# A graph block with top-2 experts: seven tiles kept in SBUF, the second bias on TensorE, scaling and high halves on ScalarE, and a 40-column one-hot

## The chip, the cores and the metric

The kernel runs on one core of a Trainium2 chip. The metric is the device time of one execution in microseconds; a profiled execution has a span beside it, from its first to its last instruction.

## What is computed

x has 6250 nodes of 256 values, and there are 106250 edges sorted by destination. Matrix products are split into half-precision high and low parts where the kernel wants more than 16 bits.

```python
xn = layernorm(x)
nb = segment_sum(edge_weight[:, None] * xn[src], dst)          # neighbours
g = leaky_relu(xn @ W1.T + b1 + (nb + nb * xn) @ W2.T + b2, 0.2)
q, k, v = split(xn @ Wqkv)                                      # 8 heads of 32
mix = layernorm(linear_attention(softmax(q, -1), softmax(k, 0), v) @ Wout) * gamma
x = x + g / max(norm(g), 1e-12) + mix
t = layernorm(x)
p = softmax(t @ Wr + br); w, e = top_k(p, 2); w = w / w.sum()
h = layernorm(t)                                                # ln_g, ln_b per expert
x = x + sum_k w[k] * (gelu(h_e @ ffn_W1[e[k]] + ffn_b1) @ ffn_W2[e[k]] + ffn_b2[e[k]])
```

## The kernel before, in words

Each engine has a program of its own; they meet at semaphores. Nodes come in 49 tiles of 128 (called nodes 0 to 48 here), edges in 52 iterations of 16 groups of 128.

**Edges.** GpSimd gathers rows of the normalised nodes, 16 indirect DMAs an iteration (`gathers`, line 687). VectorE makes one-hot matrices of W columns per group of 512 edges, a mask and then its product with the high and the low part of the weights (`hots`, lines 1181 and 1186, 8 x W = 512 columns at a time). TensorE multiplies (`edges`, 96 matmuls an iteration), and VectorE adds the window into `acc` (`adds`, line 1201), which also writes the indices of the next iteration (line 1172). The width W must hold the span of destinations of 512 edges; otherwise a flag sends all edges through a general path.

**Stages.** After a setup there are four context iterations (keys and values of 12 tiles each, with one edge iteration). Then come the nodes: node n takes edge iteration n + 5. Nodes 0 to 7 also prepare the weights of expert n (split into halves and stored to DRAM, `expert_low`, `expert_store`, then the next expert's load). From node 9 on, each node also carries one expert tile j = n - 9: 256 rows of one expert that have already been routed. The expert of a tile is picked at run time by `select`. Nodes 47 and 48 have no edges left. After node 48 the last tiles, 41 to 55, run alone ("post" in the code).

**One node with a tile, per engine.** TensorE: edges, transposes of the tile's rows (`tile_T`, line 1831, into bank 5), transposes of the last node's normalised row and of the new node, logits, q, then the up stage in four parts of 12 matmuls between the node's own products, the mix, edges, the down stage of the tile before (`tile_down`), which adds into bank 5. `tile_T` waits until the tile before has left bank 5. VectorE: `adds`, `split_x` (the high half as a cast, line 1404, and the low half, line 1406), `router_top`, `node_front`, `router_slots` (the row to be sent to the expert is normalised in line 1355), softmax, `select`, `node_back` with line 1307 (the node's result), 1317 (its normalisation) and 1319 (its statistics), `adds`, the low halves `low_h` (line 1412) and between them `tile_y` (line 1430), which reads bank 5, scales it and adds the expert's second bias. ScalarE: exponentials, gelu (line 859), high halves (line 869), square roots (line 924), then `gated` (line 890): two scaled copies of y into a buffer, and the copy of the transposed row (line 947).

**Results.** A tile's 256 results are added to the output rows by two indirect DMAs of GpSimd (`tile_out`, line 716). As two tiles can hit the same row, `tile_out` waits on `s_add` until the tile before has landed. In the loop there is one node's scatter of router rows (`scatters`, line 698) after the fourth gather of an iteration, and, from edge iteration 35 on, one `tile_out` between the two halves of gathers, for tile i - 17. The first 18 tiles (NSTORE) are written to a table in DRAM instead (`y_store`) and come back by `y_back` into 12 buffers that are free late. The order at the end is written out by hand in TAIL: the router scatters of nodes 45 to 48 stand between tile scatters, then come the late tiles 37 to 55.

**SyncE's queue** issues in order, per node: the next rows, the tile's weights (`tile_w1`, 1 MB), the store of the node, the tile's rows (`tile_rows`, which waits for the router scatters), the second weights (`tile_w2`, 1 MB) and, behind a wait for line 1430, the broadcast bias (line 493, 128 KB). After the loop it issues eight pad writes (line 590) and the post tiles' loads.

Of the kernel before, what the change touches and what calls it, by code (L numbers as in the profile page):

```python
# [4 lines left out]
F32 = mybir.dt.float32  # L5
# [8 lines left out]
P = 128  # L14
N = 6250
D = 256
# [11 lines left out]
W = 64  # L28
# [27 lines left out]
NSTORE = 18  # L56
ADD0 = 48
TAIL = ([("slots", 45), ("tile", 0), ("tile", 1), ("tile", 35), ("slots", 46), ("tile", 2), ("tile", 3), ("tile", 36), ("slots", 47),
         ("tile", 4), ("tile", 5), ("slots", 48)] + [("tile", j) for j in range(6, NSTORE)])


def program(nc, x, src, dst, edge_weight, gnn_W1, gnn_b1, gnn_W2, gnn_b2, Wqkv, Wout, gamma,
# [29 lines left out]
def whole(nc, part, xn_table, xn16_table, slots, ytab, wtab1, wtab2, x, src, dst, edge_weight, gnn_W1, gnn_b1,  # L92
# [15 lines left out]
    def cut(at, n, dt=F32):  # L108
# [121 lines left out]
    b2b = cut(9744, 2 * D).rearrange("p (h d) -> p h d", h=2)  # L230
    y = cut(10256, 2 * D).rearrange("p (a d) -> p a d", a=2)
# [31 lines left out]
    late += [view.bitcast(F32).rearrange("p (a d) -> p a d", a=2)  # L263
             for view in (xin[:, 0:2, :].rearrange("p b d -> p (b d)"), hot[0][:, :, :, :].rearrange("p k t w -> p (k t w)"),
                          hot[1][:, :, :, :].rearrange("p k t w -> p (k t w)"))]

    back = [view.rearrange("p (a d) -> p a d", a=2)
            for view in (wkv[:, 0, :, :].rearrange("p c n -> p (c n)").bitcast(F32),
# [133 lines left out]
    def _(sp):  # L402
# [75 lines left out]
        def tile_w2(j, h=0, e=None):  # L478
# [1521 lines left out]
```

## Time and profile before

| what | us |
|---|---|
| median of 3 runs (1873.47 to 1880.05) | 1875.21 |
| the profiled execution | 1881.28 |
| its span | 1879.5 |
| TensorE busy | 1451.6 (77%) |
| VectorE busy | 1243.9 (66%) |
| GpSimd busy | 1162.0 (62%) |
| ScalarE busy | 811.0 (43%) |
| mean granted TensorE clock | 0.82 |

In the profile PE is TensorE, PEld its weight loads, DVE VectorE, ACT ScalarE, POOL GpSimd and SP SyncE; a q behind a name is the engine's queue. L1430 is line 1430 of the kernel. A row of a timeline gives the start, the duration, the engine, the line, output<-inputs, the number of like instructions merged, and in brackets the idle time before it with what ended it.

### The profile page before, as it was taken

To read this page: it belongs to the slowest core of one execution; us is meant where nothing else is said; L and a number is where in the kernel's file an instruction comes from. 1 tells how busy PE (TensorE), PEld (TensorE's weight loads), DVE (VectorE), ACT (ScalarE), POOL (GpSimd) and SP (SyncE) were. 2 spreads that over 40 slices of the span, in tenths; PEclk is the share of its full clock that TensorE was granted. 3 is DMA by queue.
4 is the path that set the end of the run, shared out by engine and by line. 5 is a ranking of instruction groups with operands and counts; after the bars stand their busy time and mean duration, and the time that the engine had idled before them with its cause. 6 is when DMAs were issued, how large, how long until landed. Compare 5 with 4: busy or idle time off the path is not lost. (4 is left out here: it accounts for less than half of the span.)

```text
span 1879.5 us, 43537 instructions
## 1 busy us (share of the span) xinstructions
PE 1451.6 (77%) x13365; PEld 1208.8 (64%) x13365; DVE 1243.9 (66%) x4093; ACT 811.0 (43%) x1713; POOL 1162.0 (62%) x1080
## 2 busy tenths in 40 slices
PE   2349968777788889988999889978988866899600
PEld 1226746666677778777777767767777655789600
DVE  6965556777788777788778777877777654444200
ACT  1424413334355455545555545544544443556300
POOL 1436677777777677767777777777777533223344
PEclk9869976666788888888888888888878878999855
DMA  6554437778667666667666676766667566988533
GB/s 214 203 171 146 140 106 258 249 253 282 200 199 228 223 210 207 206 214 225 214 205 209 199 218 191 210 194 201 204 188 217 164 158 181 292 252 256 136 42 36
DMA packets 177999, 371.24 MB, mean 198 GB/s; under 512 B 26288, under 2 KB 129386, under 8 KB 161558
## 3 DMA queue, kind: packets, MB, share of 16 engines
q1 hardware_dynamic: 112852, 230.51, 37.7%
q0 software_dynamic: 61344, 137.20, 27.4%
q10 hardware_dynamic: 3746, 2.83, 0.5%
q8 instruction: 28, 0.46, 0.1%
q14 instruction: 29, 0.24, 0.0%
HBM read 299.14 MB, written 71.30 MB: 197 GB/s over the span
## 5 line engine op out<-in xcount | busy, mean ns | idle before, releaser
L687 POOL DMA_INDIRECT got<-xn_table,idx x832 | 845.6, 1016 | 348.2 <-issue 237.0
L1587 PE MATMUL bank<-arena,stage 128*128 128x256 f16 x1968 | 289.8, 306 | 0.1
L1587 PE MATMUL bank<-hot,got 128*128 128x64 f16 x4992 | 193.8, 199 | 88.4 <-DMA got<-xn_table,idx 82.0
L1587 PEld LDWEIGHTS bank<-arena,stage 128*128 128x128 f16 x1968 | 219.9, 113 | 60.5 <-issue 11.0
L1587 PEld LDWEIGHTS bank<-hot,got 128*128 128x128 f16 x4992 | 180.1, 102 | 107.7 <-DMA got<-xn_table,idx 92.8
L1587 PE MATMUL bank<-stage,arena 128*128 128x256 f16 x1968 | 223.2, 274 | 8.0 <-DMA stage<-w_table 8.0
L1587 PEld LDWEIGHTS bank<-stage,arena 128*128 128x128 f16 x1968 | 190.7, 98 | 30.8 <-issue 8.2
L859 ACT ACTIVATE arena<-bank,dabT 128x256 f32<-128x256 f32 x328 | 133.9, 472 | 57.3 <-PE bank L1587 56.5
L1186 DVE TENSOR_TENSOR hot<-mask,wT 128x512 f16<-128x512 f16 x210 | 144.4, 692 | 1.0
L698 POOL DMA_INDIRECT slots<-row,slot x98 | 103.1, 1052 | 32.1 <-issue 29.6
L924 ACT ACTIVATE sd<-mv,eps 128x1 f32<-128x1 f32 (+1 forms) x147 | 42.5, 289 | 185.3 <-DVE mv L1313 145.6
L1412 DVE TENSOR_TENSOR arena<-arena 128x512 f16<-128x512 f32 x164 | 106.4, 690 | 0.0
L1831 PE MATMUL bank<-ident,arena 128*128 128x128 f32 x224 | 48.9, 358 | 62.7 <-DVE arena L1430 38.9
L1587 PE MATMUL bank<-wqkv,nT 128*128 128x256 f32 (+1 forms) x196 | 96.5, 644 | 0.5 <-ACT nT L899 0.5
L869 ACT ACTIVATE arena<-arena 128x512 f16<-128x512 f32 x164 | 92.9, 613 | 3.2 <-PE bank L1587 1.7
L716 POOL DMA_INDIRECT out_dram<-xin,dabT x40 | 67.8, 1696 | 22.5 <-issue 9.7
L1201 DVE TENSOR_TENSOR acc<-acc,bank 128x128 f32 x208 | 59.7, 287 | 26.1 <-issue 8.6
L1831 PEld LDWEIGHTS bank<-ident,arena 128*128 128x128 f32 x224 | 32.8, 181 | 67.7 <-DMA arena<-slots 33.1
L1181 DVE TENSOR_TENSOR mask<-iota,dstT 128x512 f16<-128x512 f16 x105 | 72.4, 689 | 2.6
L1587 PE MATMUL bank<-wkv,xT 128*128 128x512 f16 (+1 forms) x294 | 73.4, 387 | 0.3 <-ACT xT L818 0.3
L1587 PE MATMUL bank<-w1T,nT 128*128 128x256 f32 (+1 forms) x196 | 61.1, 440 | 12.9 <-DVE base L1364 12.9
L904 ACT ACTIVATE eq<-qs 128x256 f32<-128x256 f32 (+1 forms) x49 | 20.4, 417 | 115.5 <-DVE qs L1257 115.5
(293 smaller groups left out, 2976.4 us busy)
## 6 DMA issues: line engine op xcount, KB each, us to landing
stage<-w_table SPq DMA_DIRECT2D x96, 1024.0 KB, 6.8
stage<-in_L_ffn_W_dram SPq DMA_DIRECT2D x16, 1024.0 KB, 11.6
w_table<-arena SPq DMA_DIRECT2D x16, 1024.0 KB
arena<-w_table SPq DMA_DIRECT2D x16, 1024.0 KB, 6.2
arena<-slots SPq DMA_DIRECT2D x56, 260.0 KB, 3.5
got<-xn_table,idx POOLq DMA_INDIRECT x832
arena<-in_L_ffn_b_dram SPq DMA_DIRECT2D x56, 128.0 KB, 6.1
acc<-in_x_dram SPq DMA_DIRECT2D x6, 1024.0 KB, 16.1
```

The costliest lines, as they stand in the source:

```text
L687: pool.indirect_dma_start(out=got[h][:, k, :], out_offset=None, in_=xn16_table[:, :], in_offset=bass.IndirectOffsetOnAxis(ap=idx[h][:, k:k ...
L698: pool.indirect_dma_start(out=slots[:, :], out_offset=bass.IndirectOffsetOnAxis(ap=slot[0:rows, k:k + 1], axis=0), in_=row[0:rows, :], in_ ...
L716: pool.indirect_dma_start(out=out[:, :], out_offset=bass.IndirectOffsetOnAxis(ap=tok[:, a:a + 1], axis=0), in_=source[:, a, :], in_offset= ...
L859: last = act.activation(h32[:, 2 * q + c, :], banks[6 + q % 2][:, c * 2 * P:(c + 1) * 2 * P], ACT.Gelu, bias=b1[:, bass.ds(e8[0] + (2 * q ...
L869: act.activation(hhl[:, 0, 2 * q:2 * q + 2, :], h32[:, 2 * q:2 * q + 2, :], ACT.Copy).then_inc(s_hh, 1)
L924: act.activation(sd[r, k + 1:k + 2], mv[r, k, 1:2], ACT.Sqrt, bias=eps[r, 0:1]).then_inc(s_sd, 1)
L1181: dve.tensor_tensor(mask[h][:, :, :], iota16[:, :].unsqueeze(1).to_broadcast(shape), dstT[:, t].unsqueeze(2).to_broadcast(shape), ALU.is_e ...
L1186: ins = dve.tensor_tensor(hot[h][:, k - 1, :, :], mask[h][:, :, :], wT[:, k - 1, t].unsqueeze(2).to_broadcast(shape), ALU.mult)
L1201: dve.tensor_tensor(view, view, psE[h][:, g * KC * W:(g + 1) * KC * W].rearrange("p (c w) -> p c w", c=KC), ALU.add).then_inc(s_acc, 1)
L1412: last = dve.tensor_tensor(split[:, 1, two_, :], wide[:, two_, :], split[:, 0, two_, :], ALU.subtract)
L1587: return pe.matmul(o, lhsT, rhs, start=start, stop=stop, **kw)
L1831: last = pe.transpose(bank[:, (2 * c + a) * P:(2 * c + a + 1) * P], xe[:, h, a, c * P:(c + 1) * P], ident[:, :])
```

## The change

Seven tiles (NKEPT, 0 to 6) stay in SBUF buffers that nothing else needs by then; tiles 7 to 36 are scattered inside the loop, from edge iteration 24 on. The table in DRAM, its writes and its reads are gone. The second biases are split once into three bf16 parts (`expert_outputs`, on VectorE in node 0); each tile's down stage ends with two matmuls of a selection matrix, addressed by a register that TensorE loads, and ScalarE's `gated` reads bank 5 itself. The factor 1/WSCALE goes into the gates. ScalarE makes the high half of a tile's rows (`split_high`, ahead of the copies of the node) and scales the router's row (mean taken as 0, the variance worked out from the one before). The router reads its logits in PSUM. W is 40.

```diff
-W = 64
+W = 40
-NSTORE = 18
+NKEPT = 7
...
-         ("tile", 4), ("tile", 5), ("slots", 48)] + [("tile", j) for j in range(6, NSTORE)])
+        ("tile", 4), ("tile", 5), ("slots", 48), ("tile", 6))
...
     SyncE: tile_w2, node
-            sp.dma_start(b2b[:, h, :], ffn_b2.rearrange("e d -> (e d)")[bass.ds(e * D, D)].partition_broadcast(P)).then_inc(s_b2[h], 16)
-            if store is not None:
-                y_store(j - 1, store)
...
     GpSimd
         def scatters(t):
             pool.wait_ge(s_slot, t + 2)
+            pool.wait_ge(s_row, t + 1)
...
-        with pool.Fori(0, (EIT - TLAG - NSTORE) // 2) as k:
+        with pool.Fori(0, (EIT - TLAG - NKEPT) // 2) as k:
             for b in range(2):
-                i = 2 * k + TLAG + NSTORE + b
+                i = 2 * k + TLAG + NKEPT + b
                 gathers(i, 0, lambda: scatters(i - (CTX_IT + 3)))
-                tile_out(i - TLAG, yg[b], tokn[b], i - TLAG - NSTORE)
+                tile_out(i - TLAG, yg[b], tokn[b], i - TLAG - NKEPT)
                 gathers(i, 1)
...
     ScalarE
-        def gated(j, dst_, stored=True, tok=None):
-            act.wait_ge(s_y1, j + 2)
+        def gated(j, dst_, bank, tok=None):
+            act.wait_ge(s_Y, j + 2)
             act.wait_ge(s_gt, j + 2)
...
-                last = act.activation(dst_[:, a, :], y[:, a, :], ACT.Copy,
+                last = act.activation(dst_[:, a, :], bank[:, a * D:(a + 1) * D], ACT.Copy,
...
+        def split_high(j, hi, bank, seen):
+            act.wait_ge(s_T, j + 2)
+            act.wait_ge(s_H, seen)
+            act.activation(hi.rearrange("p c n -> p (c n)"), bank[:, :], ACT.Copy).then_inc(s_xh, 1)
...
+            act.activation(row[0:rows, 0:D], x2n[0:rows, :], ACT.Copy, scale=rs[0:rows, 3:4]).then_inc(s_row, 1)
...
         for s in range(NSEL, PAIRS):
+            if s + 2 < PAIRS:
+                post_high(s + 2)
             if s + 1 < PAIRS:
                 post_gelu(s + 1)
-            gated(s, late[s - NKEEP])
+            gated(s, late[s - NKEEP], banks[5 + s % 2])
...
     VectorE
-            ch.did(dve.bn_stats(bn[r, 2, :], x2n[r, :]))
-            dve.bn_aggr(mv[r, 2, :], bn[r, 2, :]).then_inc(s_v, 1)
+            dve.scalar_tensor_tensor(out=mv[r, 2, 1:2], in0=mv[r, 1, 1:2], scalar=rs[r, 2:3], in1=rs[r, 2:3],
+                                     op0=ALU.mult, op1=ALU.mult).then_inc(s_v, 1)
...
-            ch.did(dve.tensor_copy(lg[r, :], banks[4][r, 256:256 + NEXP]))
-            ch.did(dve.tensor_scalar(row[r, 0:D], x2n[r, :], mv[r, 2, 0:1], rs[r, 3:4], op0=ALU.subtract, op1=ALU.mult))
-            dve.tensor_copy(hi, bank[:, :]).then_inc(s_xh, 1)
-            tile_y(j - 1, 0, j, banks[5])
...
+        def expert_outputs():
+            parts = [slice(32 * k, 32 * k + NEXP) for k in range(3)]
+            dve.wait_ge(s_b2, 16 * 3)
+            ch.did(dve.memset(b2sel[:, :, :], 0.0))
+            ch(dve.memset(b2hml[:, :], 0.0))
+            for k, p in enumerate(parts):
+                ch.did(dve.tensor_copy(b2sel[p, :, :], ident[p, 32 * k:32 * k + NEXP].unsqueeze(2).to_broadcast([NEXP, NEXP, P])))
...
                 dve.tensor_copy(bT[:, :, :].rearrange("p c e -> p (c e)"), banks[7][:, 272:288]).then_inc(s_lnc, 1)
+                expert_outputs()
                 dve.tensor_copy(b1[:, :].rearrange("p (e c) -> p e c", c=HC),
...
     TensorE
+            if c == HC - 1:
+                pe.wait_ge(s_lnc, 2)
+                e = pe.value_load(seli[0:1, bass.ds(j, 1), 1:2].rearrange("p a b -> p (a b)"), min_val=0, max_val=NEXP - 1)
+                for a in range(2):
+                    last = mm(bank[:, a * D:(a + 1) * D], b2sel[0:64 + NEXP, bass.ds(e, 1), :].rearrange("p a n -> p (a n)"),
+                              b2hml[0:64 + NEXP, :], False, a == 1, skip_group_check=True)
...
         def tile_T(j):
             if not_first(j):
-                pe.wait_ge(s_y1, j)
+                pe.wait_ge(s_yg, j)
```

## Rows read from the trace of the kernel before

**Rows 1.** Stretches: us, busy us (instructions) of each engine, clock, DMA share, GB/s
```profile
400.00:500.00 100.00, 73.05 (x611) 62.20 (x611) 72.34 (x233) 35.31 (x64) 73.85 (x71) 0.67 0.77 257
800.00:900.00 100.00, 89.19 (x892) 76.05 (x891) 81.25 (x293) 52.68 (x114) 69.61 (x69) 0.86 0.66 209
1755.00:1879.00 124.00, 15.78 (x144) 13.89 (x142) 4.76 (x7) 8.26 (x18) 55.91 (x36) 0.58 0.37 48
```

**Rows 2.** Timeline of the end (start us, us, engine, line, idle): GpSimd, then TensorE
```profile
1756.83 1.55 POOL L716 DMA_INDIRECT out_dram<-got,dabT  x1 [7.56 <-ACT xin L890]
...
1869.19 1.55 POOL L716 DMA_INDIRECT out_dram<-hot,dabT  x1 [3.83 <-issue]
...
1765.38 5.40 PE L1587 MATMUL bank<-arena,acc 128*128 128x256 f16 x48
```

**Rows 3.** Timeline of GpSimd while the last expert tiles run
```profile
1633.83 1.55 POOL L716 DMA_INDIRECT out_dram<-acc,dabT  x1 [9.44 <-DMA out_dram<-acc,dabT]
...
1646.54 1.55 POOL L716 DMA_INDIRECT out_dram<-acc,dabT  x1 [9.30 <-DMA out_dram<-acc,dabT]
...
1702.01 1.55 POOL L716 DMA_INDIRECT out_dram<-ek,dabT  x1 [7.67 <-DMA out_dram<-wkv,dabT]
...
1713.23 1.55 POOL L716 DMA_INDIRECT out_dram<-xT,dabT  x1 [7.81 <-DMA out_dram<-ek,dabT]
```

**Rows 4.** Chain of waits, one expert tile to the next: start us, us, what
```profile
1660.56 0.44 PE bank L1831 x4
...
1671.48 0.44 PE bank L1831 x4
```

**Rows 5.** Timeline at the seam after the node loop: GpSimd, VectorE, GpSimd, TensorE
```profile
1512.55 1.62 POOL L716 DMA_INDIRECT out_dram<-wkv,dabT  x1 [19.38 <-DMA wkv<-y_table]
...
1515.18 0.34 DVE L1374 CAST slot<-dabT 128x2 int32<-128x2 f32 x1
...
1532.02 0.99 POOL L698 DMA_INDIRECT slots<-row,slot  x1 [0.30 <-issue]
...
1539.34 1.09 PE L1831 MATMUL bank<-ident,arena 128*128 128x128 f32 x4 [13.12 <-DMA arena<-slots]
```

**Rows 6.** Timeline of VectorE: line 1307 of nodes 9, 18, 29 and 46
```profile
517.38 0.47 DVE L1307 SCALAR_TENSOR_TENSOR x<-t,rs 128x256 f32<-128x256 f32 x1
...
748.16 0.48 DVE L1307 SCALAR_TENSOR_TENSOR x<-t,rs 128x256 f32<-128x256 f32 x1
...
1033.26 0.48 DVE L1307 SCALAR_TENSOR_TENSOR x<-t,rs 128x256 f32<-128x256 f32 x1
...
1500.41 0.48 DVE L1307 SCALAR_TENSOR_TENSOR x<-t,rs 128x256 f32<-128x256 f32 x1
```

**Rows 7.** Timeline of TensorE in the node loop
```profile
832.34 0.65 PE L1831 MATMUL bank<-ident,arena 128*128 128x128 f32 x4 [2.05 <-DVE arena L1430]
...
837.02 2.77 PE L1587 MATMUL bank<-arena,stage 128*128 128x256 f16 x12
...
843.54 1.47 PE L1587 MATMUL bank<-arena,stage 128*128 128x256 f16 x12
```

**Rows 8.** GpSimd awaiting indices, 500 to 1000 and 1080 to 1480: us, times, longest
```profile
POOL got L687 <- DVE idx L1172: 43.2, 19, 3.8
...
POOL got L687 <- DVE idx L1172: 0.9, 3, 0.3
```

**Rows 9.** Groups of instructions by line: busy us, mean ns of one, idle before
```profile
L1587 PE MATMUL bank<-hot,got 128*128 128x64 f16 x4992 | 193.8, 199 | 88.4 <-DMA got<-xn_table,idx 82.0 <-DVE hot L1186 3.3 <-issue 1.9
...
L1186 DVE TENSOR_TENSOR hot<-mask,wT 128x512 f16<-128x512 f16 x210 | 144.4, 692 | 1.0
...
L1430 DVE SCALAR_TENSOR_TENSOR arena<-bank,arena 128x512 f32<-128x512 f32 x56 | 38.4, 686 | 47.1 <-PE bank L1587 47.1
...
L818 ACT ACTIVATE xT<-bank 128x512 f16<-128x512 f32 x48 | 28.0, 585 | 29.3 <-PE bank L1587 29.2
```

**Rows 10.** Timeline of ScalarE in the node loop, with a register load before it
```profile
815.23 1.28 ACT L859 ACT_TABLE_LOAD   x1 [0.52 <-issue]
```

More of the change, by code:

```diff
@@ L89, in __call__, with whole @@
         self.settle()
[L92 removed]
+def whole(nc, part, xn_table, xn16_table, slots, wtab1, wtab2, x, src, dst, edge_weight, gnn_W1, gnn_b1,
           gnn_W2, gnn_b2, Wqkv, Wout, gamma, Wr, br, ln_g, ln_b, ffn_W1, ffn_b1, ffn_W2, ffn_b2, out):
@@ L262, in whole @@
     late += [cut(6144, 2048)[:, k * 2 * D:(k + 1) * 2 * D].rearrange("p (a d) -> p a d", a=2) for k in range(4)]
[L263 to L267, printed above, removed]
+    late += [xin[:, 0:2, :].rearrange("p b d -> p (b d)").bitcast(F32).rearrange("p (a d) -> p a d", a=2)]
+    late += [acc_flat[:, 9216 + k * 2 * D:9216 + (k + 1) * 2 * D].rearrange("p (a d) -> p a d", a=2) for k in range(2)]
+    assert len(late) == NLATE
+    kept = [view.rearrange("p (a d) -> p a d", a=2)
             for view in (wkv[:, 0, :, :].rearrange("p c n -> p (c n)").bitcast(F32),
@@ L563, in _ @@
         sp.dma_start(b1raw, ffn_b1).then_inc(s_w, 16)
+        for k in range(3):
+            sp.dma_start(b2raw[32 * k:32 * k + NEXP, :], ffn_b2).then_inc(s_b2, 16)
         xn_load(0)
@@ L572, in _ @@
         node(SEL0 + 1, s=1, j=0)
[L573 to L577 removed]
+        with sp.Fori(SEL0 + 2, FULL - 1) as n:
             node(n, s=n - SEL0, j=n - (SEL0 + 1))
[L579 to L582 removed]
         for n in range(FULL - 1, NT):
@@ L938, in node @@
                     if b is None:
-                        gated(j - 1, late[j - 1 - NKEEP])
+                        gated(j - 1, kept[j - 1] if j <= NKEPT else late[j - 1 - NKEEP], banks[5])
                     else:
-                        gated(j - 1, yg[b], stored, tokn[b])
+                        gated(j - 1, yg[b], banks[5], tokn[b])
             if isinstance(e, int) and e == 0:
@@ L945, in node, with x2T_copy @@
                 high2(e)
+        def x2T_copy(n):
+            rows = rows_of(n)
             act.wait_ge(s_x2T, n + 1)
@@ L959, in _ @@
         node(SEL0 + 1, SEL0, j=0)
-        with act.Fori(0, NSTORE // 2) as k:
+        for n in range(SEL0 + 2, SEL0 + 2 + NKEPT):
+            node(n, n - 1, j=n - SEL0 - 1)
+        with act.Fori(0, (NKEEP - NKEPT) // 2) as k:
             for b in range(2):
-                n = 2 * k + SEL0 + 2 + b
+                n = 2 * k + SEL0 + 2 + NKEPT + b
                 node(n, n - 1, j=n - (SEL0 + 1), b=b)
-        with act.Fori(0, (NKEEP - NSTORE) // 2) as k:
-            for b in range(2):
-                n = 2 * k + SEL0 + 2 + NSTORE + b
-                node(n, n - 1, j=n - (SEL0 + 1), b=b, stored=False)
-        n = SEL0 + 1 + NKEEP
-        node(n, n - 1, j=NKEEP, b=(NKEEP - 1) % 2, stored=False)
-        for n in range(n + 1, NT):
+        assert (NKEEP - NKEPT) % 2 == 0
+        for n in range(SEL0 + 2 + NKEEP, NT):
             node(n, n - 1, j=n - SEL0 - 1)
+        j = NSEL - 1
+        split_high(j, xh, banks[5], 4 * j + 1)
+        x2T_copy(FULL)
         gate_exp(FULL)
-        j = NSEL - 1
         expert_of(j)
@@ L978, in _ @@
             high_h(j, q)
-        gated(j - 1, late[j - 1 - NKEEP])
-        gated(j, late[j - NKEEP])
+        gated(j - 1, late[j - 1 - NKEEP], banks[5])
+        gated(j, late[j - NKEEP], banks[5])
         def post_gelu(s):
@@ L1580, in _ @@
                 post_h(s + 1)
-            tile_y(s, s % 2, loads(s), banks[5 + s % 2])
     @block.tensor
```

161 lines of the change are left out of this document (61 added, 100 removed).

## The prediction

> **What bounds it now.** I read the end of the span first, then went back in time. The stretch table [rows 1] shows TensorE doing 16 us of work in the last 124 us while GpSimd is busy for 56. The timeline of the end says why [rows 2]: the output tiles are scattered one after another, each waiting for the adds of the one before. From 1756.83 to 1869.19 are 17 equal steps of 6.61 us, and the last tile's first issue stands 10.3 us ahead of the span's end (1879.5). TensorE's last group ends at 1770.8. So for over 100 us the kernel waits for a backlog of scatters, not for arithmetic. While expert weights still stream in, the same step takes 12.7 us early and 11.2 later [rows 3], beside a TensorE that needs 10.92 us per expert tile (96 matmuls and four transposes, from one tile to the next in the chain of waits [rows 4]); there the backlog cannot shrink. Before that, at the seam, tile 0 comes back from DRAM 19.4 us late. The scatter of router rows queued behind it goes out at 1532.02, though its slots stood at 1515.5, and TensorE idles 13.1 us [rows 5].
>
> In the node loop I took the start of one fixed instruction per node [rows 6]. Nodes 9 to 18 take 25.64 us each, nodes 18 to 29 25.92, nodes 29 to 46, where GpSimd has a tile's scatter beside its 16 gathers, 27.48. The first part is a cycle of latencies: TensorE waits 2.05 us for line 1430 [rows 7], and GpSimd has time over, 43.2 us of waiting for indices in 500 us. In the second part that is 0.9 us in 400 [rows 8]: GpSimd's own issue time sets the pace.
>
> **The change, part by part**, against the profiled execution (1881.28 us, 1.8 more than its span).
>
> *Scatters moved out of the tail: -96.* Of the 18 stored tiles 11 leave the queue at the end. The rest, 28 steps of 6.6 to 11 us from 1493 on, are soon through, and GpSimd stands waiting for TensorE well before the last tile. Then the end hangs on TensorE: without line 1430's 0.69 us the second-last tile, a down stage of some 5.3 us ahead of the last, is gated by about 1766.4, its step ends at 1773.0, and 10.3 us for the last tile gives 1783.3: 96.2 before 1879.5. The cover: a step no longer than TensorE's tile. At 11.2 against 10.92 plus the new matmuls it is about even; I put +1, at worst 15 x 1.6 = +24 if the step of 12.7 stays.
>
> *Late nodes: -12.* Kept tiles need no way back, so tiles 0, 1 and 35 are issued from 1493 and the router scatter goes out by about 1516. TensorE is free at 1526.2 and starts about 2 us later, as in other nodes, rather than at 1539.34: -11. The scatters behind keep their order, so the gain is carried on. The bias load and its wait for line 1430, behind which SyncE's pad writes are queued, is gone: -1. Bounds 0 and -14 (no wait left).
>
> *Expert tiles after the nodes: +1.* Each gets two 256-column bf16 matmuls at 10.92/100, 0.11 us: 15 x 0.22 = +3.3. The high half moves from VectorE to ScalarE, 0.59 as for the like copy of line 818 [rows 9]. ScalarE's gelu now stands behind the wait for the next tile's transposes, about 5 us into that up stage, with some 5 us left before the down stage needs it; if that cover went it would cost 15 x 1. The y_table reads and bias loads leave the DMA engines: -2.
>
> *A register load on TensorE's queue per tile: +1.* No row shows one there. ScalarE stands still 0.52 us at the same load [rows 10]. Lower bound nothing, since matmuls handed over before run on; upper 56 x 0.52 = 29. I take a value near the lower end: TensorE's groups of a tile follow each other without a gap across its loop branch.
> The Trainium skill, DMA: Bandwidth & Descriptors, Latency and other measured facts, gives a floor of about 600 ns for a tensor_load; an estimate from that page, paid in full in the 15 late tiles, would be +9 for this term. No run here shows it yet.
>
> *Nodes without a tile scatter (9 to 18): -7.* VectorE loses statistics, row scaling, cast, line 1430 and the logits copy; a one-hot step (0.69 for 512 columns) has 320: between 0.43 and 0.69, I take 0.5. But the cycle runs through TensorE's 15 us from transposes to mix, which stays (ScalarE's split ahead of the x2 copy adds 0.2), and through ScalarE, whose gates (two PSUM reads, some 0.8) replace line 1430 and its hop. That gives 24.9 for 25.64. Bounds 0 and -20: GpSimd's own time, 25.64 less 2.2 of waiting, is 23.4.
>
> *Nodes with it (18 to 46): +6.* Now 28 nodes are GpSimd's instead of 17: 23.4 plus two issues of 1.85 is 27.1, together 758 for 752.15 before. At 27.48 it would be +17; bounds 0 and +17. What VectorE saves here is worth nothing, since GpSimd is late next.
>
> *Before node 9: -1.5.* Expert preparation: the next expert's load waits for VectorE's low halves, and VectorE's chain is about 1 us shorter: 8 x 0.9 = -7 (0 to -11). Node 0: the bias tables, 13 chained operations, four of them 1024 columns wide (some 1.3 each, twice a one-hot step), stand ahead of the semaphore for which TensorE and ScalarE wait: +7.5 (5 to 10). Context stage: 384 edge matmuls of 39 ns (193.8 us over 4992); 40 columns for 64 save nothing to 5.6: -2. SyncE's three extra loads lie ahead of a row that is needed some 30 us later: nothing.
>
> **Sum:** -96 +1 -12 +1 +1 -7 +6 -1.5 = -107.5. The profiled execution would take 1773.8; the median of the runs, 1875.21, stands 6.1 below it, so I forecast **1768**.
>
> **Rivals.**
> *The scatter steps stay too long (0.13).* GpSimd falls behind TensorE after the nodes by up to 24 us: 1775 to 1792. For: the steps of 12.7, though y_table reads ran beside them. Against: the later 11.2.
> *GpSimd's load in the loop costs more (0.12).* Eleven more scatters share the DMA engines with the gathers. At 29 us a node: 28 x 1.9 = +53, 1821. Against: 27.48 was measured with all of that in it.
> *The cycle shrinks more (0.10).* GpSimd's 23.4 without scatter (-13 more), no rise in the nodes with it (-6), experts and late nodes at their bounds (-6): 1743.
> *TensorE falls to its lower level (0.04): slower.* Between 400 and 500 us the granted clock is 0.67 (a mean over two levels, 1.2 GHz or 0.5 and 2.4 GHz or 1), with TensorE 73% busy; at 800 to 900 it is 0.85, with 89% [rows 1]. Fewer edge columns and longer waits for gathers make TensorE idle more in each node. A run of 12 up matmuls takes 2.77 us soon after a pause and 1.47 later in the node [rows 7]. If the 15 us behind the first run went the slow way, each of 37 nodes would take 13 us more: 2250. From 2.9 us a node the gain is eaten. Against: the loop holds 0.85 though TensorE waits in every node.
> The Trainium skill, TensorE: Matmul & The Clock Gate, Part 1, says that this engine is slow by default and that activity releases it; the trace agrees (0.67 against 0.85), and by that rule a loop bound by GpSimd would have a slower TensorE.
> That the narrower one-hot misses edges I rule out: no group of 512 sorted destinations in these inputs spans more than 34 nodes, and it holds 40.
>
> **Numbers.** The likeliest case has 0.60; 0.01 is left for no change. Range **1740 to 1798**: it takes in the first rival, the shrinking cycle and the bounds of the loop's terms. A measurement here tells about 0.3% (6 us) from no change: faster 0.95, same 0.01, slower 0.04.
>
> **What would show it.** Right: GpSimd idle between tile scatters after the nodes, waiting for ScalarE's gates; the span's end 12 to 14 us behind the last matmul; nodes 19 to 46 near 27 us with GpSimd hardly waiting for indices; no wait of 13 us on TensorE in the last nodes; node 0 longer by about 7 us. Wrong: GpSimd waiting for its own adds to the end; a granted clock below 0.75 in the loop; a gap on TensorE ahead of the two bias matmuls of each tile; nodes above 29 us.

## The result, and the profile after

| what | before | after |
|---|---|---|
| median of four runs, us | 1877.63 (1873.47 to 1886.27) | 1781.16 (1778.84 to 1782.68) |
| profiled execution, us | 1881.28 | 1782.68 |
| its span, us | 1879.5 | 1780.9 |

The ratio is 0.9479, with a 95% interval of 0.9442 to 0.9517: 5.2% faster. The forecast was 1768 with 1740 to 1798, so the time lies inside the range and 13 us above the forecast. (The median before is 1877.63 here, not 1875.21, because a fourth execution of the kernel before, 1886.27, came with the change's.)

The end first. These are rows of GpSimd's timeline in the last nodes, while the post tiles run, and at the end, in the changed kernel; they answer to [rows 5], [rows 3] and [rows 2].

```profile
1520.13 0.99 POOL L660 DMA_INDIRECT slots<-row,slot  x1 [0.30 <-issue]
...
1606.11 1.55 POOL L675 DMA_INDIRECT out_dram<-got,dabT  x1 [3.38 <-DMA out_dram<-got,dabT]
...
1618.72 1.55 POOL L675 DMA_INDIRECT out_dram<-got,dabT  x1 [9.02 <-ACT got L844]
...
1763.09 1.55 POOL L675 DMA_INDIRECT out_dram<-acc,dabT  x1 [6.94 <-ACT acc L844]
...
1769.60 1.55 POOL L675 DMA_INDIRECT out_dram<-acc,dabT  x1 [3.10 <-DMA out_dram<-acc,dabT]
```

In the last nodes the scatter of router rows that stood behind tile 0 goes out at 1520.13, before the change at 1532.02. Up to 1606.11 (tile 40) GpSimd waits for its own adds; from 1618.72 (tile 41, the first post tile) on it stands waiting for ScalarE's gates (line 844). Only the very last tile waits for the adds of the one before again. TensorE's timeline shows the rest of that story.

```profile
1739.17 0.38 PE L1562 MATMUL bank<-arena 72*128 72x256 bf16 x2
...
1750.31 0.39 PE L1562 MATMUL bank<-arena 72*128 72x256 bf16 x2
...
1766.47 0.38 PE L1562 MATMUL bank<-arena 72*128 72x256 bf16 x2
```

One expert tile takes 1750.31 less 1739.17, or 11.14 us, against 10.92 [rows 4]. The difference, 0.22, is the two bias matmuls, which have no idle time in front of them. TensorE ends at 1766.85, the span 14.05 later; before, 108.7 us lay between these two points.

Line 1285 is the changed kernel's line for the node's result, as line 1307 was [rows 6]. Its rows for nodes 9, 18, 29, 46 and 48, in VectorE's timeline:

```profile
516.67 0.48 DVE L1285 SCALAR_TENSOR_TENSOR x<-t,rs 128x256 f32<-128x256 f32 x1
...
739.56 0.48 DVE L1285 SCALAR_TENSOR_TENSOR x<-t,rs 128x256 f32<-128x256 f32 x1
...
1039.59 0.48 DVE L1285 SCALAR_TENSOR_TENSOR x<-t,rs 128x256 f32<-128x256 f32 x1
...
1504.12 0.48 DVE L1285 SCALAR_TENSOR_TENSOR x<-t,rs 128x256 f32<-128x256 f32 x1
...
1551.52 0.48 DVE L1285 SCALAR_TENSOR_TENSOR x<-t,rs 106x256 f32<-106x256 f32 x1
```

Nodes 9 to 18 take 222.9/9 = 24.77 us each (before 25.64), nodes 18 to 46 take 764.6/28 = 27.31 (before 26.87), and from node 46 to node 48 it is 47.4 (before 58.0, with the long wait of [rows 5] in it). GpSimd's waits for indices, of 500 to 740 and of 1080 to 1480, answer to [rows 8]:

```profile
POOL got L648 <- DVE idx L1150: 17.6, 9, 3.6
...
POOL got L648 <- DVE idx L1150: 0.9, 3, 0.3
```

Some 1.8 us a node where no tile is scattered, and next to none where one is. The stretch table of the changed kernel (columns as in [rows 1], the third row is the stretch of the post tiles):

```profile
400.00:500.00 100.00, 73.02 (x607) 61.52 (x608) 59.46 (x206) 36.62 (x67) 72.97 (x69) 0.64 0.74 251
800.00:900.00 100.00, 88.43 (x836) 74.76 (x836) 61.36 (x253) 53.09 (x119) 77.46 (x74) 0.81 0.67 194
1610.00:1720.00 110.00, 110.00 (x1010) 98.92 (x1009) 40.54 (x91) 70.15 (x151) 28.86 (x19) 1.00 0.75 225
1755.00:1779.00 24.00, 11.85 (x109) 10.37 (x106) 2.08 (x3) 4.50 (x11) 7.36 (x5) 0.85 0.28 33
```

The granted clock at 400 to 500 us is 0.64 after 0.67, at 800 to 900 it is 0.81 after 0.86, and it is 1.00 in the post tiles. The waits of TensorE from node 46 on, which answer to the last row of [rows 5]:

```profile
1509.24 1.09 PE L1805 MATMUL bank<-ident,arena 128*128 128x128 f32 x4 [2.95 <-DMA arena<-slots]
...
1533.13 1.09 PE L1805 MATMUL bank<-ident,arena 128*128 128x128 f32 x4 [3.82 <-DMA arena<-slots]
...
1580.90 6.84 PE L1562 MATMUL bank<-stage,arena 128*128 128x256 f16 x48 [7.38 <-DMA stage<-w_table]
...
1595.23 1.09 PE L1805 MATMUL bank<-ident,arena 128*128 128x128 f32 x4 [7.26 <-DMA arena<-slots]
```

The wait of 13.12 us is gone; what is left of it is 3 to 4 us a node. The two waits of over 7 us at tiles 40 and 41 come back below. These are the same two in the kernel before:

```profile
1588.16 7.00 PE L1587 MATMUL bank<-stage,arena 128*128 128x256 f16 x48 [8.00 <-DMA stage<-w_table]
...
1599.01 1.09 PE L1831 MATMUL bank<-ident,arena 128*128 128x128 f32 x4 [3.85 <-DMA arena<-slots]
```

So the wait for the weights was there already (8.00), and the one for tile 41's rows has grown from 3.85 to 7.26.

The spans differ by 98.6 us. Cut at the same instructions, they part as follows ("node n" is the start of its result on VectorE; "TensorE's end" is the end of its last matmul). The last column is a second traced execution of the changed kernel (the run "the change again" below, 1783.57 us), against the same trace of before.

| stretch | forecast | measured | second trace |
|---|---|---|---|
| up to node 9 | -1.5 | -0.7 | 0.0 |
| nodes 9 to 18 | -7 | -7.9 | -5.0 |
| nodes 18 to 46 | +6 | +12.3 | +8.1 |
| nodes 46 to 48 | -12 | -10.6 | -9.4 |
| node 48 to TensorE's end | +2 | +2.9 | +3.0 |
| TensorE's end to the end of the span | -95 | -94.7 | -94.3 |
| sum | -107.5 | -98.6 | -97.7 |

Nodes 18 and 46 in the second trace:

```profile
743.10 0.48 DVE L1285 SCALAR_TENSOR_TENSOR x<-t,rs 128x256 f32<-128x256 f32 x1
...
1503.41 0.48 DVE L1285 SCALAR_TENSOR_TENSOR x<-t,rs 128x256 f32<-128x256 f32 x1
```

Two executions of one kernel differ by 3 to 4 us in a stretch of the loop, so a difference of that size between two traces of the loop shows nothing by itself.

### The profile page after: what moved, and what is told of

Read it like the earlier page. It is cut to its first block, busy times and chain, and to the rows that moved or that the text cites. A ratio compares the mean times of both kernels' runs of the same rounds, so it can differ in the third digit from the quotient of the medians.

```text
span 1780.9 us, 43554 instructions
## 1 busy us (share of the span) xinstructions
PE 1437.7 (81%) x13477; PEld 1198.6 (67%) x13478; DVE 1055.3 (59%) x3797; ACT 848.7 (48%) x1829; POOL 1154.0 (65%) x1080
## 4 chain that ended last, share of the span: by engine, by line
PE 35%; POOL 21%; DMA 14%; issue 14%; DVE 9%; ACT 3%; SPq 2%; DVEq 1%; POOLq 0%; ACTq 0%
PE bank L1562 33%; POOL got L648 16%; DMA stage<-in_L_ffn_W_dram 6%; DMA got<-xn_table,idx 4%; DMA arena<-slots 3%; POOL slots L660 3%; POOL out_dram L675 2%; PE bank L1805 2%; DVE arena L1432 1%; DVE st L1034 1%; ACT L885 1%; DVE stage L1067 1%; DMA dst<-in_dst_dram 1%; DVE arena L1067 1%; DVE acc L1110 1%
## 5 line engine op out<-in xcount | busy, mean ns | idle before, releaser
L648 POOL DMA_INDIRECT got<-xn_table,idx x832 | 832.3, 1000 | 322.7 <-issue 239.7
L1562 PE MATMUL bank<-hot,got 128*128 128x40 f16 x4992 | 167.7, 183 | 126.4 <-DMA got<-xn_table,idx 121.1
L1562 PEld LDWEIGHTS bank<-hot,got 128*128 128x128 f16 x4992 | 155.4, 98 | 146.6 <-DMA got<-xn_table,idx 131.3
L1562 PE MATMUL bank<-stage,arena 128*128 128x256 f16 x1968 | 222.9, 273 | 7.4 <-DMA stage<-w_table 7.4
L675 POOL DMA_INDIRECT out_dram<-xin,dabT x62 | 106.4, 1717 | 35.8 <-issue 24.5
L1164 DVE TENSOR_TENSOR hot<-mask,wT 128x320 f16<-128x320 f16 x210 | 102.1, 490 | 1.0
L852 ACT ACTIVATE arena<-bank 128x512 f16<-128x512 f32 x41 | 24.5, 597 | 137.8 <-PE bank L1805 137.8
L1562 PE MATMUL bank<-dabT,stage 128*128 (+1 forms) x256 | 53.0, 341 | 38.4 <-DMA stage<-in_L_ffn_W_dram 29.5
L1562 PEld LDWEIGHTS bank<-dabT,stage 128*128 128x128 f32 x256 | 52.4, 316 | 39.1 <-issue 30.2
L1263 DVE BATCH_NORM_STATS2 bn<-bank 128x6 f32<-128x256 f32 (+1 forms) x49 | 21.2, 432 | 89.3 <-PE bank L1562 89.3
L1150 DVE TENSOR_SCALAR idx<-srcT 128x8 int32 (+1 forms) x106 | 21.1, 200 | 80.1 <-PE bank L1562 78.7
```

The lines of the kernel that those rows point to most:

```text
L648: pool.indirect_dma_start(out=got[h][:, k, :], out_offset=None, in_=xn16_table[:, :], in_offset=bass.IndirectOffsetOnAxis(ap=idx[h][:, k:k ...
L675: pool.indirect_dma_start(out=out[:, :], out_offset=bass.IndirectOffsetOnAxis(ap=tok[:, a:a + 1], axis=0), in_=source[:, a, :], in_offset= ...
L852: act.activation(hi.rearrange("p c n -> p (c n)"), bank[:, :], ACT.Copy).then_inc(s_xh, 1)
L1164: ins = dve.tensor_tensor(hot[h][:, k - 1, :, :], mask[h][:, :, :], wT[:, k - 1, t].unsqueeze(2).to_broadcast(shape), ALU.mult)
L1562: return pe.matmul(o, lhsT, rhs, start=start, stop=stop, **kw)
```

## The experiments

Four questions: which part of the change brings what, what a scatter in the loop costs, why seven tiles and not more, and what is left at the seam. Runs of one group were timed against the kernel before on one chip, so their ratios are compared. The changed kernel was timed twice.

| kernel | median, us | ratio | 95% interval |
|---|---|---|---|
| the change | 1781.16 | 0.9479 | 0.9442 to 0.9517 |
| the change again | 1781.60 | 0.9469 | 0.9447 to 0.9492 |
| kept tiles alone, on the kernel before | 1794.37 | 0.9543 | 0.9525 to 0.9560 |
| kept tiles and W = 40 alone | 1781.24 | 0.9487 | 0.9462 to 0.9512 |
| the change with W = 64 | 1792.92 | 0.9537 | 0.9519 to 0.9555 |
| the change without the moves to ScalarE | 1778.07 | 0.9448 | 0.9428 to 0.9467 |
| no scatters in the loop (work left out) | 1710.96 | 0.9101 | 0.9083 to 0.9118 |
| eleven kept | 1789.25 | 0.9510 | 0.9481 to 0.9539 |
| nine kept | 1783.77 | 0.9486 | 0.9470 to 0.9502 |
| eleven kept, small weights (work left out) | 1768.63 | 0.9412 | 0.9385 to 0.9438 |
| pad writes first | 1777.17 | 0.9447 | 0.9426 to 0.9467 |
| pad writes first, without the moves | 1774.59 | 0.9437 | 0.9414 to 0.9460 |
| pad writes first, on kept tiles and W = 40 alone | 1775.68 | 0.9459 | 0.9433 to 0.9485 |

### Which part brings what

**The kept tiles alone.** In the kernel before, the table in DRAM goes and the seven buffers come; bias, high halves, scaling and W stay.

```diff
-NSTORE = 18
+NKEPT = 7
     GpSimd
-        with pool.Fori(0, (EIT - TLAG - NSTORE) // 2) as k:
+        with pool.Fori(0, (EIT - TLAG - NKEPT) // 2) as k:
...
     SyncE
-        for j in range(6, NBACK):
-            y_back(j)
```

> The kernel before with the first part of the change alone: seven tiles kept, tiles 7 to 36 scattered in the loop, no table in DRAM; everything else (bias on VectorE, high halves and row scaling on VectorE, W = 64) as before. Theory (the tail is the whole gain, the loop with scatters is GpSimd's): nodes 9 to 18 as before at 25.6 us, nodes 19 to 46 at 27.4 as nodes 29 to 46 were before, late nodes and tail as in the changed kernel; the changed kernel's 1781 plus 8 for nodes 9 to 18, plus 3 in the later loop, plus 5 before node 1, minus 3 for the missing bias matmuls: about 1794. Rival (the moves off VectorE carry the loop with scatters): nodes 19 to 46 at 29 us or more, 1840 or above.

1794.37, as the theory said. The kept tiles bring the time to 0.9543 of that before: 87 us (1881.08 to 1794.37), where the whole change brings 96 to 98. In its trace nodes 9 to 18 take 25.75 us, nodes 18 to 46 take 27.35. That is the rate of the changed kernel (27.31 and 27.15), although VectorE has all its old work: in these nodes its relief is worth nothing.

**The width alone on top of them.**

```diff
-W = 64
+W = 40
```

(The last two buffers of late results move from the one-hot matrices, now too small, into the accumulator, as in the change.)

> The kernel before with two parts alone, the seven kept tiles and W = 40; bias, high halves, scaling and statistics stay on VectorE. Theory (of the 12 us between the kept tiles alone and the whole change nearly all is the width): nodes 9 to 18 at 24.7 to 25.0 us, total 1783 to 1787, with 3 us less after the nodes because the bias matmuls are missing, and no tables in node 0. Rival (the wait of TensorE for line 1430 stands in the cycle, whatever the width): nodes 9 to 18 at 25.5, 1790 to 1794.

1781.24: the two parts together are as fast as the whole change. VectorE's timeline of this kernel, nodes 9 and 18:

```profile
511.20 0.48 DVE L1256 SCALAR_TENSOR_TENSOR x<-t,rs 128x256 f32<-128x256 f32 x1
...
736.49 0.48 DVE L1256 SCALAR_TENSOR_TENSOR x<-t,rs 128x256 f32<-128x256 f32 x1
```

225.3/9 = 25.03 us a node with line 1430 and its wait still in place (24.77 in the later run with the pad writes first; the changed kernel has 24.77 and 25.08). The rival is out.

**The width taken back.**

```diff
-W = 40
+W = 64
```

> The changed kernel with W back at 64. VectorE gets 0.2 us back on each of six one-hot steps a node and on the adds. Theory (VectorE is on the path only up to node 18): nodes 9 to 18 longer by 0.4 to 0.8 each, the stretch before node 0 by 3 to 5, nodes 19 to 46 within 3 us in all: 1785 to 1792. Rival (VectorE's time counts in every node): 1.3 us in each of 48 nodes, 1840.

1792.92, just above the theory's range and far below the rival's. The traced execution is the fastest of its four (1787.06). Nodes 9 and 18 of this kernel:

```profile
511.76 0.48 DVE L1285 SCALAR_TENSOR_TENSOR x<-t,rs 128x256 f32<-128x256 f32 x1
...
742.78 0.48 DVE L1285 SCALAR_TENSOR_TENSOR x<-t,rs 128x256 f32<-128x256 f32 x1
```

231.0/9 = 25.67 us a node, as before the change, with bias, scaling and high halves all off VectorE. Nodes 18 to 46 take 27.23, so nothing of the width is seen there.

**The moves to ScalarE taken back.**

```diff
     VectorE
+            dve.tensor_copy(hi, bank[:, :]).then_inc(s_xh, 1)
             dve.wait_ge(s_xh, j + 1)
...
+            dve.tensor_scalar(row[r, 0:D], x2n[r, :], rs[r, 3:4], None, op0=ALU.mult).then_inc(s_row, 1)
     ScalarE
-                split_high(j, xh, banks[5], 4 * j + 1)
...
-            act.activation(row[0:rows, 0:D], x2n[0:rows, :], ACT.Copy, scale=rs[0:rows, 3:4]).then_inc(s_row, 1)
```

> The changed kernel with both moves to ScalarE undone (high halves of a tile's rows and the scaling of the router's row on VectorE again), W stays 40. Theory (in nodes 9 to 18 the narrow one-hot alone shortens the cycle, the moves lie in time that VectorE has over): nodes 9 to 18 at 24.6 to 25.1 us, nodes 19 to 46 as they are, expert tiles after the nodes as they are: 1779 to 1786. Rival (VectorE's sum counts in the cycle): 1.1 us more in nine nodes, 1792.

1778.07, 3 us below the change, with intervals that overlap. Nodes 9 to 18 take 24.76. The moves bring nothing; that they cost something is not shown.

So the gain has two sources: kept tiles, and the width. By the ratios the width brings some 11 us (0.9543 to 0.9487, and 0.9537 to 0.9479); the traces place 6.5 us of it (25.75 to 25.03) to 8.1 (25.67 to 24.77) in the nine nodes, and where the rest lies is not shown. The bias on TensorE and the two moves add up to no difference that these runs can tell.

### What a scatter in the loop costs

```diff
                 gathers(i, 0, lambda: scatters(i - (CTX_IT + 3)))
-                tile_out(i - TLAG, yg[b], tokn[b], i - TLAG - NKEPT)
                 gathers(i, 1)
```

(Inside the loop are the scatters of tiles 7 to 34, 28 of them; those of 35 and 36 stand in TAIL, among the last nodes, and stay.)

> The changed kernel without the scatters inside the loop: the results of tiles 7 to 34 are computed but not added to the output. Theory (GpSimd's issue time of 2 x 1.9 us a node, less the 2 us that it waits per node without them, is what makes nodes 19 to 46 slower): all nodes from 9 on at 24.7 us, 28 x 2.6 = 73 less, about 1708. Rival (the later nodes are slow because gathers and weights land late, whoever issues): nodes 19 to 46 at 26.5 or more, 1760 or above.

1710.96, 70 us below the change. VectorE's timeline of this kernel, nodes 18 and 46:

```profile
740.02 0.48 DVE L1283 SCALAR_TENSOR_TENSOR x<-t,rs 128x256 f32<-128x256 f32 x1
...
1429.48 0.48 DVE L1283 SCALAR_TENSOR_TENSOR x<-t,rs 128x256 f32<-128x256 f32 x1
```

689.5/28 = 24.62 us a node, all the way to node 46: without scatters the late nodes are as fast as the early ones. The rival (late data, whoever issues) is out. A scatter in the loop costs (764.6 - 689.5)/28 = 2.7 us, or 2.5 by the second trace of the change (760.3). GpSimd's waits for indices without the scatters, from 760 to 1420 us:

```profile
POOL got L648 <- DVE idx L1148: 47.5, 27, 3.1
```

That is 1.8 us in each of these 26.8 nodes; the changed kernel has 0.1 there. The two issues of a scatter take 1.74 us and 0.3 each in this stretch, together 4.1. So 1.7 of them fill time in which GpSimd would wait, and 2.4 lengthen the node; 0.1 to 0.3 is not accounted for. Whether the scatters' own traffic delays the gathers by that much was not tested.

### Why seven tiles and not more

If a scatter costs 2.5 to 2.7 us in the loop and nothing under a post tile, more tiles should be kept. Eleven fit, in one new buffer and three that are idle after node 0.

```diff
-NKEPT = 7
+NKEPT = 11
...
+                         wout[:, :, :].rearrange("p c d -> p (c d)"), wallT[:, 0:2 * D], spare[:, :], bds[:, :, :, :].rearrange("p a c n -> p (a c n)"))]
```

> The changed kernel with eleven tiles kept: four more buffers (one new, three of tables no longer needed after node 0), so scatters in the loop start four nodes later and the tail has four more steps. Theory (a scatter in the loop costs 2.6 us, a step in the tail hides under the 11.1 us of an expert tile): 4 x 2.6 = 10 less, about 1771, and GpSimd waits for ScalarE again by about 1660. Rival (the tail has no room): GpSimd stays behind to the end, 4 steps of 6.5 us more, 1797; a mean outcome (late steps of 9 to 11 us) lies at 1775.

1789.25: the theory fell, and the trace shows the rival's mechanism, at less than its price of 1797. The loop did gain (node 48 at 1535.3, 16.2 us earlier than in the change), but the end gave back 21.6. GpSimd's timeline of this kernel:

```profile
1678.81 1.68 POOL L677 DMA_INDIRECT out_dram<-got,dabT  x1 [7.50 <-DMA out_dram<-got,dabT]
...
1689.79 1.82 POOL L677 DMA_INDIRECT out_dram<-arena,dabT  x1 [7.44 <-DMA out_dram<-got,dabT]
...
1761.67 1.55 POOL L677 DMA_INDIRECT out_dram<-xin,dabT  x1 [3.15 <-DMA out_dram<-arena,dabT]
...
1768.12 1.55 POOL L677 DMA_INDIRECT out_dram<-acc,dabT  x1 [3.05 <-DMA out_dram<-xin,dabT]
```

It waits for its own adds to the end. While weights stream, a step is 10.98 us in these rows (11.1 in the mean of eight, from 1645.46 to 1734.45), beside a tile of 11.14 on TensorE. What is behind when the post tiles begin therefore stays behind, and is worked off at 6.45 us a step only once the weights have ended.

**Nine kept** (two of the four buffers):

```diff
-NKEPT = 7
+NKEPT = 9
...
+                         wout[:, :, :].rearrange("p c d -> p (c d)"), wallT[:, 0:2 * D])]
```

> The changed kernel with nine tiles kept. With eleven the loop gained 16 us and the end lost 21, because while expert weights stream a scatter step takes 11.1 to 11.3 us beside a TensorE tile of 11.14, so what is behind at the first tile after the nodes stays behind. Theory (a break-even between seven and eleven): the loop gains 5 to 8, GpSimd stays behind by one or two steps to the end: 1780 to 1787. Rival (steps shorten enough to catch up): 1774 to 1776.

1783.77: node 48 comes 8.0 us earlier than in the change, and the end takes all of that back (TensorE's last matmul stands 22.8 us ahead of the span's end, for 14.05 with seven and 35.9 with eleven). In time, seven and nine cannot be told apart. With eleven the median is 8 us higher, but its six executions spread from 1778.65 to 1797.08 and its interval overlaps the others, so that eleven cost something is likely and not shown. The gain of 10 us that the theory had is excluded: 1771 would be a ratio of 0.9415.

**Is it the weights?** In the kernel with eleven kept, the post tiles load 64 KB for each 1 MB of weights.

```diff
+            some = 2 * W1N // 16 if isinstance(s, int) and s >= NSEL else 2 * W1N
-            sp.dma_start(wb[h][:, 0:2 * W1N], wtab1[bass.ds(e * P, P), :]).then_inc(s_wt1[h], 16)
+            sp.dma_start(wb[h][:, 0:some], wtab1[bass.ds(e * P, P), 0:some]).then_inc(s_wt1[h], 16)
...
```

(The second weights, in `tile_w2`, are reduced in the same way.)

> The kernel with eleven kept tiles, but from tile 41 on a sixteenth of each expert's weights is loaded (64 KB for 1 MB, the rest of the buffer keeps what an earlier tile left), so that these tiles' results are others. Theory (a scatter's landing is long because its packets wait behind the weights' in the DMA engines): from tile 41 on the landing falls from 8.2 us to about 3.9 and the step to 6.6, GpSimd catches up with TensorE within five tiles, and the end is TensorE's: about 1535 + 229 = 1764 of span, 1766 in all, 23 below the kernel with eleven tiles and full weights. Rival (TensorE's reads of SBUF or ScalarE's gates make the step long): steps stay at 11, 1786.

1768.63, close to the theory's 1766. The DMA issues of 1610 to 1720 in the kernel with full weights (count, then median us from issue to landing):

```profile
out_dram<-got,dabT POOLq DMA_INDIRECT x14, 8.6
```

The same view with small weights:

```profile
out_dram<-got,dabT POOLq DMA_INDIRECT x11, 3.8
```

And GpSimd's timeline with small weights:

```profile
1614.72 1.55 POOL L679 DMA_INDIRECT out_dram<-got,dabT  x1 [2.98 <-DMA out_dram<-got,dabT]
...
1621.28 1.55 POOL L679 DMA_INDIRECT out_dram<-got,dabT  x1 [3.14 <-DMA out_dram<-got,dabT]
...
1669.53 1.55 POOL L679 DMA_INDIRECT out_dram<-arena,dabT  x1 [7.70 <-ACT arena L848]
```

The landing falls from 8.6 to 3.8 us, the step from 11.1 to 6.56 (1614.72 to 1621.28), and by 1669.53 GpSimd waits for ScalarE. The stretch of 1610 to 1720, full weights first:

```profile
1610.00:1720.00 110.00, 110.00 (x1009) 98.89 (x1008) 39.22 (x89) 68.41 (x148) 31.99 (x20) 1.00 0.76 237
```

With small weights:

```profile
1610.00:1720.00 110.00, 110.00 (x1009) 98.98 (x1008) 39.50 (x89) 68.51 (x148) 39.85 (x25) 1.00 0.41 69
```

TensorE is busy for all of the 110 us at a clock of 1.00 (2.4 GHz) in both, and ScalarE for 68.4 and 68.5; the DMA share falls from 0.76 to 0.41. So neither TensorE nor ScalarE makes the step long: it is the weights' traffic. Where the scatters' packets meet it (in the DMA engines, as the expectation has it, or in memory) is not shown.

### What is left at the seam

In the changed kernel TensorE waits twice for over 7 us at tiles 40 and 41 (7.38 and 7.26, the rows above). SyncE's queue there (start us, us, issues):

```profile
1554.81 19.24 SPq L483 DMA_DIRECT2D stage<-w_table  x2
...
1574.83 9.54 SPq L555 DMA_DIRECT2D slots<-padrow  x8
...
1589.19 0.40 SPq L499 DMA_DIRECT2D arena<-slots  x1
```

The second weights of tile 40 wait for TensorE until 1574, and the eight pad writes stand behind them, though VectorE had written their addresses by 1565.

```diff
-        tile_w2(NSEL - 1)
         sp.wait_ge(s_bases, 1)
         for k in range(NEXP):
...
+        tile_w2(NSEL - 1)
         sp.wait_ge(s_list, 1)
```

> The changed kernel with SyncE's eight pad writes issued ahead of the second weights of tile 40 instead of behind them. In the changed kernel these weights wait 17.8 us for TensorE with the pad writes queued behind, though their addresses stand at 1565; TensorE then waits 7.3 us for the rows of tile 41. Theory: the pad writes go out 9 us earlier, tile 41 starts about 6.5 us earlier, and the end follows: about 1775. Rival (the scatters behind the nodes have no room for it): GpSimd stays one step behind until the weights end, and gives back 3 to 6 us: 1778 to 1781.

1777.17. TensorE's timeline:

```profile
1584.40 7.29 PE L1561 MATMUL bank<-stage,arena 128*128 128x256 f16 x48 [11.26 <-DMA stage<-w_table]
...
1594.16 4.10 PE L1561 MATMUL bank<-acc,arena 128*128 128x256 f16 x36 [1.81 <-DVE acc L1376]
```

The wait ahead of tile 41 is gone, but the one ahead of tile 40's second half grew from 7.38 to 11.26, because its weights now stand behind the pad writes. TensorE ends 5.2 us earlier (1761.67 against 1766.85), the span 5.2 (1775.7), and the median is 4.0 lower, with ratios whose intervals overlap (0.9447 and 0.9479). GpSimd kept up.

**With the moves taken back as well** (this edit and that of the moves together):

```diff
-        tile_w2(NSEL - 1)
         sp.wait_ge(s_bases, 1)
...
+            dve.tensor_copy(hi, bank[:, :]).then_inc(s_xh, 1)
...
+            dve.tensor_scalar(row[r, 0:D], x2n[r, :], rs[r, 3:4], None, op0=ALU.mult).then_inc(s_row, 1)
```

> The changed kernel with the pad writes first and both moves to ScalarE undone: the two edits that each came out 3 to 4 us lower alone. If they add up: 1774. If the moves were only noise: 1777, as the pad writes alone.

1774.59 (1771.99 to 1776.17), against 1781.60 of the changed kernel beside it: 7.0 us lower, 0.4%, the lowest median of the kernels that do all the work. It is the 1774 expected if the two add up, but the intervals of the two ratios still overlap (0.9414 to 0.9460, 0.9447 to 0.9492), so that they add up is not shown.

**And on the kept tiles and the width alone** (the second kernel of the first group, with this edit):

```diff
-        tile_w2(NSEL - 1)
         sp.wait_ge(s_bases, 1)
...
+        tile_w2(NSEL - 1)
         sp.wait_ge(s_list, 1)
```

> The kernel before with the kept tiles, W = 40 and the pad writes first; bias, high halves, scaling and statistics all on VectorE, no bias matmuls, no tables in node 0. Theory (these parts of the change bring nothing): as the changed kernel with the pad writes first, 1775 to 1779. Rival (they bring a few us that the single runs hid): 1781 or more.

1775.68, in the theory's range. The bias on TensorE, the moves and the new statistics bring nothing here either. They do cost TensorE time: in this trace it ends at 1750.20, 11.5 us earlier than in the changed kernel with this edit. But the span ends 21.2 us after that, not 14.0, and four of GpSimd's last five scatters wait for its own adds, so the end takes back most of what TensorE gained.

Three pairs differ in the order of the pad writes alone. In each the edit has the lower ratio (by 0.0032, 0.0011 and 0.0028), no pair alone clear of the noise; in the traces the stretch from node 48 to TensorE's end is shorter by 4.8, 5.0 and 9.3 us.

**The change again**, beside these three:

> The changed kernel once more, beside the next three runs, so that differences of a few us are read on one chip: 1781, between 1777 and 1784.

1781.60, as the first time.

## Why the prediction was right, and where it was not

The forecast was 13 us low. The stretches of the table miss by 8.9 together, 6.3 of it in nodes 18 to 46. The other 4.6 is the step from a traced execution to the median: 6.1 was taken off for it, the distance in the kernel before, and the traced execution after stands only 1.5 above its median (1782.68, 1781.16).

**The tail (-96, +1 for GpSimd's pace): right**, -94.7, by the mechanism named: the end hangs on TensorE and 14 us behind its last matmul. The first rival, that scatter steps stay too long, came near. A step is as long as a tile while weights stream, so the change wins its whole tail only because GpSimd was through with the backlog at the first post tile (its own adds were the wait up to 1606.11, ScalarE's gates from 1618.72). Four tiles more, and that rival happened.

**Late nodes (-12): right**, -10.6 and -9.4; the router scatter no longer stands behind a tile from DRAM (1520.13 for 1532.02).

**Expert tiles and the register load (+1, +1): right in sum** (+2.9), **by entries that cancel**, with the load at its lower bound. A tile grew by 0.22 us, which is the two matmuls, +3.3 in 15 tiles as forecast. Three waits for weights in the post tiles of the kernel before (1.56, 0.19 and 0.73 us) are gone, -2.5, close to the -2 put down for less traffic. The wait ahead of tile 41 grew by 3.4 us, where the sum had -1 for pad writes that go out sooner; the two waits before it (tile 40's 8.00 and one of 4.27) shrank by 1.1. The group of the bias matmuls, that of the high half on ScalarE (0.597, taken as 0.59), and three that are read further below:

```profile
L1562 PE MATMUL bank<-hot,got 128*128 128x40 f16 x4992 | 167.7, 183 | 126.4 <-DMA got<-xn_table,idx 121.1 <-DVE hot L1164 3.3 <-issue 1.7
...
L1164 DVE TENSOR_TENSOR hot<-mask,wT 128x320 f16<-128x320 f16 x210 | 102.1, 490 | 1.0
...
L852 ACT ACTIVATE acc<-bank 128x512 f16<-128x512 f32 x15 | 9.0, 597 | 56.8 <-PE bank L1805 56.8
...
L1404 DVE CAST arena<-ident 8x1024 bf16<-8x1024 f32 x3 | 2.0, 682 | 0.1
...
L1562 PE MATMUL bank<-arena 72*128 72x256 bf16 x112 | 21.5, 272 | 0.0
```

There is no idle time in front of the matmuls that wait for the register: the last figure of their group is 0.0. The floor of about 600 ns from the Trainium skill, DMA: Bandwidth & Descriptors, Latency and other measured facts, is not seen as time here: +9 by it, nothing by the trace. TensorE is busy for 110.00 of the 110 us from 1610 to 1720, so the load must have run beside matmuls handed over before.

**Nodes 9 to 18 (-7): the size was right (-7.9 and -5.0) and the reason was not, which is luck.** The step named line 1430's wait replaced by ScalarE's gates as what shortens the cycle. The runs show the width: with W = 40 and line 1430 in place 25.0 and 24.8, with line 1430 gone and W = 64 25.67. Six one-hot steps of some 0.69 are 0.49 now, 1.2 us a node. The narrower edge matmuls also save TensorE 0.5 us a node (167.7 us for 193.8 in 52 iterations). The cycle gave back 0.6 to 0.9 in all, and which of the two it came from no run separates.

**Nodes 18 to 46 (+6): the term that was mis-sized**, +12.3, inside its bounds of 0 and +17. The mechanism was right (GpSimd's issue time, no waits for indices). The step took GpSimd's node without a scatter, 23.4, plus two issues of 1.85, as 27.1. 1.85 is an issue of 1.55 and 0.3, as at the end [rows 2]; between gathers it is 1.74 and 0.3, 0.4 more for the two, while the rest of the node came out 0.2 below 23.4. The measured 27.31 is 0.2 longer in 28 nodes, which is the missing 6 us; in the second trace it is 27.15 and +8.1, so part of the 6 is chance. The rate of the kernel before for the same load, 27.48 [rows 6], would have given +17, and the truth lay between.

**Up to node 9 (-1.5): the sum was right (-0.7) by errors that cancel.** The bias tables took 5.1 us of VectorE, not 7.5: a cast of 8 x 1024 is 0.68 us (the fourth row above), about half of what was taken from the one-hot step. Node 0 is 2.5 us longer (33.0 for 30.5), not 7. TensorE's wait for them, in the changed kernel and then in the kernel before:

```profile
279.75 6.99 PE L1562 MATMUL bank<-dabT,stage 128*128 128x1 f32 x32 [8.85 <-DVE dabT L1420]
```

```profile
279.93 6.99 PE L1587 MATMUL bank<-dabT,stage 128*128 128x1 f32 x32 [5.03 <-DVE dabT L1440]
```

The wait is 3.8 us longer. Node 0's result comes 4.6 us earlier, where -2 was put down for the context stage (with the kept tiles alone, at 64 columns, 3.0 earlier, so the narrower matmuls are not all of it). The saving of 7 in expert preparation did not come: from node 0 to node 9 it is 240.8 us with W = 40 and no tables (both such runs), 241.6 before, 245.0 to 248.0 in the nine traces with 40 columns and the tables.

**The other rivals.** TensorE did not fall to its lower level in the loop: 0.81 at 800 to 900 us (0.83 in the second trace), where it was 0.86 before (the prediction's text has 0.85 for this row), and 0.85 at 1080 to 1480, where it was 0.84. The Trainium skill, TensorE: Matmul & The Clock Gate, Part 1, would have it slower in a loop that GpSimd sets; the change against the kernel without scatters in the loop agrees, 0.83 and 0.88 at 760 to 1420 us. The stretch of 1080 to 1480 is no test of it, because GpSimd set the pace there before the change too. TensorE ran a little more at the lower level before node 9. The stretch of 300 to 510 us with W = 64 (the change otherwise):

```profile
300.00:510.00 210.00, 165.97 (x1366) 140.33 (x1365) 145.93 (x463) 87.56 (x158) 160.74 (x148) 0.67 0.76 254
```

and in the changed kernel:

```profile
300.00:510.00 210.00, 160.80 (x1296) 136.04 (x1297) 131.24 (x456) 82.51 (x146) 154.43 (x142) 0.64 0.73 248
```

0.67 against 0.64, a mean over the two levels of 1.2 and 2.4 GHz; it was 0.67 or 0.68 in all three kernels with 64 columns, and 0.61 to 0.64 in all eleven runs with 40. TensorE's busy time there is 161 us of 210, where it was 160 before. A cost cannot be read from it, since the runs with 40 columns and no tables need no more time up to node 9 than the kernel before. Why the kernel with W = 64 and the tables took 239.0 us from node 0 to node 9 is open.

## What to carry to other kernels

Price a scatter by where it stands: here 2.5 to 2.7 us in a loop that its issue sets, 6.6 at the end, nothing under a compute tile, but only if the queue has caught up by the first tile of that phase, because while the weights stream its step is as long as the tile and no backlog shrinks. Taking work off an engine pays only in the stretch where that engine is in the cycle; test each part alone, for two of this change's four carried all of the gain that these runs can tell. And read the queue of an issuing engine for a wait that holds back ready work behind it: one exchange of issues was worth 5.2 us in the trace and 4.0 in the medians, and two more pairs went the same way.

## What the runs showed that was not expected

- Scatters with adds land in 3.8 us beside 64 KB loads and in 8.6 beside 1 MB loads (medians of 11 and of 14). A DMA share of 0.76 was enough to make the step as long as TensorE's tile, in a kernel that never waits for its weights there.
- Reading a register from SBUF on TensorE's queue cost no time in 15 tiles in a row (11.14 less 10.92 is the two matmuls), though ScalarE stood idle for 0.52 us where it makes the same load [rows 10].
- A cast of 1024 columns on eight partitions took 0.68 us, as long as a one-hot product of 512 columns on 128 [rows 9].
- The granted clock of 300 to 510 us was 0.61 to 0.64 in the eleven runs with 40 columns and 0.67 or 0.68 in the three with 64; why is open.
